# The second layer's feed-forward branch as one local-attention pass by token and one gated-MLP pass

### Which function is being tuned?

```python
x = x + s0 * silu(moe(LN(x)))                  # layer 0, not touched
xn = LN(x)
s = gated_delta_attention(xn)                  # layer 1, not touched
g = silu(L1_ffn(xn))                           # the branch that changes
out = x + s * g

def layer(x, ...):                             # L1_ffn is two of these
    h = shift_token(x)                         # second half of the features from the token before
    q, k, v = split(h @ wqkv)                  # 1024 x 1536; 8 heads of 64
    q, k = l2norm(q) * qs, l2norm(k) * ksc
    q, k = rotary_xpos(q, k)
    # windows of 512 queries; keys of the own and the previous window, i-512 <= j <= i
    o = softmax(8 * q @ k.T, masked) @ v
    x = x + o @ wo                             # 512 x 1024
    h = layernorm(shift_token(x)) * lg + lb
    a, g = split(h @ w1 + b1)                  # 1024 x 5460
    return x + (a * gelu(g)) @ w2 + b2         # 2730 x 1024
```

### What was edited?

The branch is written anew with explicit semaphores and instruction orders by engine. The attention pass has 128 tokens on the partitions for projections, norm and rotation, then turns q and k on TensorE; step n of its loop projects token block n+5, turns block n+4, takes the scores and the weighted sums of a pair of heads of a 512-token window, and takes the output projection of block n-6. There are 32 such pairs and 32 blocks for each layer, and 43 steps with those in which the loop fills and drains. The mask is cut with affine_select on GpSimd from the blocks on the diagonal alone, the softmax's sum is a column of ones in v, the swapped copy of the projections is gone, and q, k and v stay in SBUF. The shift by one token is in the addresses of the loads. The MLP pass normalises by token (bn_stats) while the matmuls of the window before run, turns the result on TensorE, and in the second layer forms the silu with Tanh and writes x1 + s1 * silu itself; the last stage is gone. The weights come in the order in which SBUF holds them. The diff, cut to its core (waits and set-up are left out where a line is only "..."):

```diff
-def emit_l1ffn(b: Bld, xn1_bf, silg_d):
-    ...
-def emit_final_combine(b: Bld, x1, s1, silg, out):
-    ...
+def ffn_fills(w):
+    if w == 0:
+        return [[(f, 128 * f, 512)] for f in range(4)]
+    mid = [[(4 * w - 5 + f, 0, 128 * f), (4 * w + f, 128 * f, 512)] for f in range(1, 4)]
+    return [[(4 * w, 0, 512)]] + mid + [[(4 * w - 1, 0, 512)]]
+def ffn_blocks(w, j):
+    own = [(f, 4 * w + f) for f in range(j + 1)]
+    if w == 0:
+        return own
+    return own + [(i + 1, 4 * w - 4 + i) for i in range(j, 4)]
+def emit_ffn_attn(b: Bld, l, xp_bf, xres_d, xatt_p, zero_rows):
+    ...
+        def scores(n, f):
+            w, p = divmod(n, 4)
+            F = fill0(n) + f
+            if f == 0 and p == 0:
+                eng.wait_ge(dv_qt.sem, dv_qt.at(4 * w + 4))
+                eng.wait_ge(ac_kt.sem, ac_kt.at(4 * w + 4))
+            if F >= 2:
+                eng.wait_ge(ac_x.sem, ac_x.at(F - 1))
+            for kc, lo, hi in ffn_fills(w)[f]:
+                for hh in range(2):
+                    ps = slice(64 * hh, 64 * hh + 64)
+                    inst = nc.tensor.matmul(
+                        Sb[F % 2][:, 512 * hh + lo:512 * hh + hi],
+                        kT[(kc // 4) % 3][ps, 512 * p + 128 * (kc % 4):512 * p + 128 * (kc % 4) + 128],
+                        qT[w % 2][ps, 512 * p + lo:512 * p + hi], start=True, stop=True)
+            inst.then_inc(pe_s.sem, 1)
+        def project(c, kind):
...
+            for kc in range(8):
+                inst = nc.tensor.matmul(rbank(u)[:], xT[w % 2][:, 512 * kc + 128 * j:512 * kc + 128 * j + 128],
+                                        wqkv[:, 1536 * kc + 512 * kind:1536 * kc + 512 * (kind + 1)],
+                                        start=(kc == 0), stop=(kc == 7))
...
+        def pv(n, half):
...
+            for j in (2 * half, 2 * half + 1):
+                blocks = ffn_blocks(w, j)
+                for hh in range(2):
+                    o0 = 65 * (2 * (j % 2) + hh)
+                    for i, (f, kc) in enumerate(blocks):
+                        s0 = 1024 * f + 512 * hh + 128 * j
+                        v0 = 520 * (kc % 16) + 65 * (2 * p + hh)
+                        inst = nc.tensor.matmul(Ob[:, o0:o0 + 65], P[n % 2][:, s0:s0 + 128], vr[:, v0:v0 + 65],
+                                                start=(i == 0), stop=(i == len(blocks) - 1))
+            inst.then_inc(pe_pv.sem, 1)
...
+        for n in range(FIRST, LAST):
+            c, ct, m, mt = n + 5, n + 4, n - 6, n - 5
+            if 0 <= n < NPAIR:
+                scores(n, 0)
+                scores(n, 1)
+            if 0 <= c < NT:
+                project(c, 0)
+            if 1 <= n <= NPAIR:
+                pv(n - 1, 0)
+            if 0 <= c < NT:
+                project(c, 1)
+            if 0 <= ct < NT:
+                eng.wait_ge(dv_f.sem, dv_f.at(2 * ct + 2))
+                if n - 6 >= 0:
+                    eng.wait_ge(ac_ot.sem, ac_ot.at(n - 5))
+                for kind in range(2):
+                    for p in range(4):
+                        inst = nc.tensor.transpose(Xb[:, 512 * kind + 128 * p:512 * kind + 128 * (p + 1)],
+                                                   nrm[kind][:, 128 * p:128 * (p + 1)], identb[:])
+                inst.then_inc(pe_t.sem, 1)
+            if 0 <= m < NT:
+                wo_half(m, 0)
+            if 0 <= n < NPAIR:
+                scores(n, 2)
+                scores(n, 3)
+            if 1 <= n <= NPAIR:
+                pv(n - 1, 1)
+            if 0 <= m < NT:
+                wo_half(m, 1)
+            if 4 <= n < NPAIR:
+                scores(n, 4)
+            if 0 <= c < NT:
+                project(c, 2)
+            if 0 <= mt < NT:
+                w, j = divmod(mt, 4)
+                eng.wait_ge(dv_n.sem, dv_n.at(2 * (4 * w + 4)))
+                eng.wait_ge(ac_kt.sem, ac_kt.at(min(ct + 1, NT)))
+                if mt >= 1 and ct >= NT:
+                    eng.wait_ge(ac_ot.sem, ac_ot.at(mt))
+                for p in range(4):
+                    inst = nc.tensor.transpose(Xb[:, 128 * p:128 * (p + 1)],
+                                               osb[w % 2][:, 512 * j + 128 * p:512 * j + 128 * (p + 1)], identb[:])
+                inst.then_inc(pe_to.sem, 1)
...
+        def expo(n, f):
...
+            eng.activation(P[n % 2][:, 1024 * f:1024 * (f + 1)].rearrange("p (h x) -> p h x", h=2)[:, :, lo:512],
+                           Sb[F % 2][:].rearrange("p (h x) -> p h x", h=2)[:, :, lo:512], AF.Exp,
+                           bias=bnd[:, 0:1], scale=8.0).then_inc(ac_x.sem, 1)
+        def unload(c, kind):
...
+            r = rbank(("qk"[kind], c))
+            eng.activation(sq[kind][:], r[:], AF.Square).then_inc(ac_sq.sem, 1)
+            eng.activation(raw[kind][:], r[:], AF.Copy).then_inc(ac_raw.sem, 1)
...
+        for n in range(FIRST, LAST):
+            c, ct, mt = n + 5, n + 4, n - 5
+            if 0 <= n < NPAIR:
+                expo(n, 0)
+                expo(n, 1)
+            if 0 <= c < NT:
+                unload(c, 0)
+                unload(c, 1)
+            if 0 <= ct < NT:
+                eng.wait_ge(pe_t.sem, pe_t.at(ct + 1))
+                eng.wait_ge(dv_qt.sem, dv_qt.at(ct + 1))
+                w, j = divmod(ct, 4)
+                eng.activation(kT[w % 3][:].rearrange("p (g x) -> p g x", g=4)[:, :, 128 * j:128 * (j + 1)],
+                               Xb[:, 512:1024].rearrange("p (g x) -> p g x", g=4), AF.Copy).then_inc(ac_kt.sem, 1)
+            if 0 <= n < NPAIR:
+                expo(n, 2)
+            if 0 <= c < NT:
+                eng.wait_ge(dv_red.sem, dv_red.at(2 * c + 2))
+                if c > 0:
+                    eng.wait_ge(dv_f.sem, dv_f.at(2 * c))
+                eng.activation(lnr[:], red[:], AF.Ln).then_inc(ac_ln.sem, 1)
+                eng.wait_ge(ac_ln.sem, ac_ln.at(c + 1))
+                eng.activation(rst[:], lnr[:], AF.Exp, scale=-0.5).then_inc(ac_r.sem, 1)
+            if 0 <= n < NPAIR:
+                expo(n, 3)
+            if 4 <= n < NPAIR:
+                expo(n, 4)
+            if 0 <= c < NT:
+                eng.wait_ge(pe_v.sem, pe_v.at(c + 1))
+                if c == 0:
+                    eng.wait_ge(dv_bnd.sem, dv_bnd.at(6))
+                v0 = 520 * (c % 16)
+                eng.activation(vr[:, v0:v0 + 520].rearrange("p (h x) -> p h x", h=8)[:, :, 0:64],
+                               rbank(("v", c))[:].rearrange("p (h x) -> p h x", h=8), AF.Copy).then_inc(ac_v.sem, 1)
+            if 0 <= mt < NT:
+                eng.wait_ge(pe_to.sem, pe_to.at(mt + 1))
+                eng.activation(oT[mt % 2][:], Xb[:, 0:512], AF.Copy).then_inc(ac_ot.sem, 1)
...
+        def turn(c, kind):
...
+            eng.tensor_tensor(t1[kind][:].rearrange("p (h x) -> p h x", h=8), x3, cs.broadcast_to([128, 8, 64]), ALU.mult)
+            u3 = t2[kind][:].rearrange("p (h x) -> p h x", h=8)
+            eng.tensor_tensor(u3[:, :, 0:32], x3[:, :, 32:64], sn[:, :, 0:32].broadcast_to([128, 8, 32]), ALU.mult)
+            eng.tensor_tensor(u3[:, :, 32:64], x3[:, :, 0:32], sn[:, :, 32:64].broadcast_to([128, 8, 32]),
+                              ALU.mult).then_inc(dv_t.sem, 1)
+            eng.wait_ge(ac_sq.sem, ac_sq.at(2 * c + 1 + kind))
+            eng.tensor_reduce(red[:, 8 * kind:8 * kind + 8], sq[kind][:].rearrange("p (h x) -> p h x", h=8),
+                              AX.X, ALU.add).then_inc(dv_red.sem, 1)
...
+        for n in range(FIRST, LAST):
+            c, ct, m = n + 5, n + 4, n - 6
+            if 0 <= c < NT:
+                turn(c, 0)
+            if 1 <= n <= NPAIR:
+                norm(n - 1, 0)
+            if 0 <= c < NT:
+                turn(c, 1)
+            if 0 <= ct < NT:
+                w, j = divmod(ct, 4)
+                eng.wait_ge(pe_t.sem, pe_t.at(ct + 1))
+                eng.tensor_copy(qT[w % 2][:].rearrange("p (g x) -> p g x", g=4)[:, :, 128 * j:128 * (j + 1)],
+                                Xb[:, 0:512].rearrange("p (g x) -> p g x", g=4)).then_inc(dv_qt.sem, 1)
+            if 0 <= m < NT:
+                resid(m, 0)
+            if 1 <= n <= NPAIR:
+                norm(n - 1, 1)
+            if 0 <= m < NT:
+                resid(m, 1)
+            if 0 <= c < NT:
+                scale(c, 0)
+                scale(c, 1)
...
+        def cut(n, lo, cnt, own):
+            sgn = 1 if own else -1
+            for f in range(lo, lo + cnt):
+                s = 1024 * f + (0 if own else 1024)
+                v = P[n % 2][:, s:s + 1024].rearrange("p (h x) -> p h x", h=2)[:, :, 128 * f:128 * f + 128]
+                inst = eng.affine_select(v, v, [[0, 2], [sgn, 128]], ALU.is_ge, 0.0, base=0, channel_multiplier=-sgn)
+            return inst
+        for n in range(FIRST, LAST):
+            c = n + 5
+            if 0 <= n < NPAIR:
+                F = fill0(n)
+                eng.wait_ge(ac_x.sem, ac_x.at(F + 2))
+                inst = cut(n, 0, 2, True)
```

(209 more changed lines are left out.)

1012 lines of the change are left out of this document (358 added, 654 removed).

### What did one profiled run look like?

One profiled execution on the slowest core, in us unless ns is written; L12 is line 12 of the kernel. 1 busy time (PEld: TensorE's weight loads), 2 busy tenths in 40 slices (PEclk: granted clock), 3 DMA queues, 4 the chain that ended last, 5 costly groups with the idle time before them and its releaser, 6 DMA issues.

```text
span 18915.4 us, 160075 instructions; the slowest of 8 cores (18740.4 to 18915.4 us)
## 1 busy us (share of the span) xinstructions
PE 10070.7 (53%) x46439; PEld 3867.6 (20%) x46920; DVE 6372.6 (34%) x11993; ACT 3730.0 (20%) x7153; POOL 2638.0 (14%) x2993
## 2 busy tenths in 40 slices
PE   1121212137772243433478556688687767877871
PEld 0111111112220010111166422111133221112330
DVE  5434343443335233332355403322222232222222
ACT  0111111111110212112144302233211223331110
POOL 0101010100000000000045300144200002440000
PEclk8555555568886566666699877755698876557785
DMA  3010101023334100000044221111200111111003
GB/s 88 22 41 23 40 20 43 20 43 69 69 72 140 23 25 10 24 13 21 21 99 95 74 68 43 31 39 38 69 34 23 52 34 40 44 57 39 14 20 127
DMA packets 1082333, 882.19 MB, mean 47 GB/s; under 512 B 767860, under 2 KB 903572, under 8 KB 1079188
## 3 DMA queue, kind: packets, MB, share of 16 engines
q1 hardware_dynamic: 946580, 543.57, 11.5%
q0 software_dynamic: 134912, 328.34, 6.3%
HBM read 478.99 MB, written 302.51 MB: 41 GB/s over the span
## 4 chain that ended last, share of the span: by engine, by line
PE 48%; DVE 21%; issue 9%; ACT 7%; DMA 7%; SPq 6%; POOL 2%; DVEq 1%; another core or an unknown queue 0%; ACTq 0%; POOLq 0%; PEldq 0%
PE ffc_pA L2412 4%; PE ffc_pY L2440 3%; PE ffc_pG L2420 3%; PE a_psQ L1707 3%; PE ffa_pP L2001 3%; DVE a_rrow L942 3%; PE a_psW L1712 2%; PE ffb_pO L2183 2%; DVE a_phs L841 2%; PE ffb_pD L2185 2%; PE ffb_pS L2197 2%; SPq L2487 2%; POOL ffb_p L2209 2%; PE ffa_pQ L2021 1%; PE ffb_pBc L2147 1%
## 5 line engine op out<-in xcount | busy, mean ns | idle before, releaser
L2209 POOL TENSOR_TENSOR ffb_p<-ffb_e,ffb_mask 128x512 bf16<-128x512 bf16 x960 | 1094.5, 1152 | 964.1 <-ACT ffb_e L2203 522.9
L2412 PE MATMUL ffc_pA<-ffc_hn,ffc_w 128*128 128x512 bf16 x2752 | 721.7, 406 | 304.4 <-DVE ffc_hn L2399 301.2
L855 POOL TENSOR_TENSOR a_phkt<-a_qk 128x256 bf16<-128x256 bf16 x512 | 376.3, 768 | 3164.1 <-ACTq L204 3164.1
L894 PE MATMUL a_psM<-a_qf,a_kf 16*128 16x128 bf16 x512 | 142.6, 278 | 1147.8 <-DMA a_phqf<-a_phq 1147.8
L2183 PE MATMUL ffb_pO<-ffb_p,ffb_v 128*64 128x512 bf16 x960 | 597.0, 622 | 293.5 <-POOL ffb_p L2209 269.1
L2201 DVE TENSOR_SCALAR ffb_cl<-ffb_pS 128x512 f32<-128x512 f32 x624 | 430.0, 691 | 955.2 <-PE ffb_pS L2197 561.3
L2420 PE MATMUL ffc_pG<-ffc_hn,ffc_w 128*128 128x512 bf16 x2752 | 706.4, 399 | 4.0
L2440 PE MATMUL ffc_pY<-ffc_m,ffc_w 128*128 128x512 bf16 x2768 | 656.7, 401 | 34.3 <-DVE ffc_m L2428 31.1
L916 PE MATMUL a_psBC<-a_rrowbf,a_ones 1*64 1x128 bf16 x512 | 143.2, 280 | 922.5 <-DVE a_rrowbf L943 922.5
L2428 DVE SCALAR_TENSOR_TENSOR ffc_m<-ffc_pA,ffc_b,ffc_gl 128x512 bf16<-128x512 f32 x352 | 264.1, 750 | 1096.0 <-ACT ffc_gl L2425 1052.7
L2197 PE MATMUL ffb_pS<-ffb_q,ffb_k 64*128 64x512 bf16 x960 | 544.6, 594 | 111.0 <-ACT ffb_e L2206 65.6
(11 more groups left out here) (394 smaller groups left out, 19921.5 us busy)
## 6 DMA issues: line engine op xcount, KB each, us to landing
moe_w<-l_w POOLq DMA_DIRECT2D x64, 1024.0 KB, 13.9
ln_x<-x SPq DMA_DIRECT2D x64, 512.0 KB, 3.6
a_phq<-a_phs SPq DMA_DIRECT2D x64, 512.0 KB, 3.4
f_xatt<-ffb_xo POOLq DMA_DIRECT2D x128, 256.0 KB, 2.3
ffc_w<-f_w SPq DMA_DIRECT2D x2, 11264.0 KB
ffc_x<-f_xatt SPq DMA_DIRECT2D x72, 256.0 KB, 4.5
xn_bf<-ln_o POOLq DMA_DIRECT2D x64, 256.0 KB, 2.3
s<-a_s POOLq DMA_DIRECT2D x32, 512.0 KB, 2.9
```

The source lines that it names most:

```text
L2209: msk = seq.step("gpsimd", lambda eng, am=am, ma=ma: eng.tensor_tensor(psb[am][:], ebf[am][:], maskb[:, 512 * ma:512 * (ma + 1)], ALU.mult ...
L2412: ii = nc.tensor.matmul(psA[pb2][:], w1sb[:, 5632 * kc + 128 * pc:5632 * kc + 128 * pc + 128], hn[:, 512 * kc:512 * (kc + 1)], start=(kc = ...
```

### What were the times without the change?

| | us |
|---|---|
| median of 2 runs | 19030.29 |
| the runs | 18884.14, 19176.44 |
| span of the profiled execution (slowest core) | 18915.4 |
| spans of its cores | 18740.4 to 18915.4 |
| busy: TensorE / VectorE / ScalarE / GpSimd | 10070.7 / 6372.6 / 3730.0 / 2638.0 |

### Faster or slower?

Faster: a run takes 23.3% less time than it did.

The changed kernel takes 14437.45 us (median of two runs, 14377.39 and 14497.51) where 19030.29 stood: a ratio of 0.767, 95% interval 0.750 to 0.784. The profiled execution took 14496.0 us on its slowest core, against 18915.4, so 4419 us went.

The account below looks back on a forecast made before the run. No engine at its peak bound the old stages; new ones were sized by MLP matmuls and attention steps of four waiting engines. MLP 2240 plus attention 1310 make 3550 us for 7585, so 18,915 becomes 14,900, between 14,500 and 15,500.

Parts of the forecast that it names:

- no engine at its peak: Replaced stages, 7585 of 18915 us on the slowest core: none is held by an engine at its peak.
- The attention step: Attention pass: 17 us a step, four balanced engines waiting for one another in fixed orders; 32 steps make 545 us.
- 40 narrow matmuls and 12 turns: TensorE in an attention step: about 4 us as an estimate, beside 9.2 us of 512-column matmuls, 13 us together.
- The scores: Attention step: counted among 24 + 8 + 10 matmuls of 512 columns, 9.2 us at 219 ns each.
- Filling, draining and loads: Attention pass outside its 32 steps: filling, draining and first loads about 110 us, giving 655 per layer.
- The MLP's matmul: MLP pass: 245 ns a matmul, between 219 and 266; 4224 per layer make 1035 us.
- a denser stream would meet the lower clock: MLP pass: reason for taking 245 ns a matmul; a lower clock throughout would add 180 us.
- everything else in them: MLP pass beyond its matmuls: 25 us for turns, 60 us for first weights, first LN and drain; 1120 per layer.
- the forecast's sum of 14,880: Whole kernel: span of 18,915 us less a saving of about 4035, given as 14,900.
- The last stage's 385 us: MLP pass: LN, bias, silu and last sum run beside the matmuls, with no time of their own.
- The one way to a slower kernel: GpSimd selects in attention: about 11 us each instead of under one, step 90 us, kernel near 19,600; slower 0.01.

### Why was the prediction right in its direction and too high in its size?

**The main cause.** The four old projection and attention stages took 2111 and 2116 us a layer, and the new attention pass takes 505 and 510; that is 3212 of the 4419 us won on the slowest core. Most of it is overlap. With the same instructions, but with TensorE waiting behind each piece until the next engine had used it, the pass took 1594 and 1587 us: 1089 of the 1606 us a layer come back. Some 311 of them are TensorE's own busy time, which grew from 358 to 669 us as its granted clock fell from 0.91 to 0.55: the overlap pays twice, by hidden waits and by a TensorE that is kept busy and gets a higher clock. The remaining 517 are for everything else that differs between the old stages and the new pass run without overlap, such as less work and no trips of q, k and v through DRAM; no run takes these apart. (TensorE itself seldom waited for these trips: in the two old stages of the first layer once, for 13.4 us, for a load of k.) Leaving the dropped work out of the old kernel (swapped projections, mask products, most sums by matmul) won 346 us a layer, of which the mask on GpSimd alone won 200. So the work of no single engine bound the old stages, as the forecast said (no engine at its peak). That a chain through four engines did fits these runs, but the overlap was taken from the new pass alone; no run added overlap to the old stages.

**What the busy share hid.** The old attention stage had TensorE busy for 975 of 1234 us at a clock of 0.54. This looks like a bound and was none: without the mask product on GpSimd, and with nothing taken from TensorE, the stage fell to 1033. The Trainium skill ("Trainium Kernel Development and Optimization", Performance Expectations) warns that the busy time of matmuls says little about how near a kernel is to its limit and names the busy share of weight loads among the better ones. The traces agree: by its matmuls TensorE was busier in the old stage (79%) than in the new pass (358 of 505 us, 71%), but its weight loads were busy for 187 of 1234 us (15%) in the old stage and for 179 of 505 (35%) in the new pass.

**The attention step was mis-sized.** The forecast took 17 us a step, from 13 us of TensorE at full clock and some waiting. Most steps measure 13.32 us, of which about 2.7 are TensorE's waits, so 2.4 us of the error are TensorE's work and 1.3 its waits. The estimate of about 4 us for 40 narrow matmuls and 12 turns was twice too high: twenty narrow ones take 0.60 us and the turns 0.77 together, 2.0 in all. The scores were counted at 219 ns for each 512 columns, but the two heads of a pair run side by side on the two halves of the rows: 2048 columns take 0.54 us where one after another they would take 0.87. The Trainium skill ("TensorEngine Tiling (Array Packing)", Key Properties) says that different tiles of the array can run matmuls in parallel, and this trace agrees. With 3.7 us less in 64 steps, 236 us of the error are here. Filling, draining and loads were taken at 110 us a layer; 505 - 32 x 13.32 = 79 and 510 - 426 = 84 are left for them, another 57.

**The MLP's matmul was mis-sized.** The forecast took 245 ns for a matmul, between the 219 and 266 of the trace before, on the thought that a denser stream would meet the lower clock. That thought failed on the slowest core: the denser stream held 216 ns, at a granted clock of 0.97 and 0.95 in the two passes, close to the higher level of 2.4 GHz. At that pace the 4224 matmuls of a pass take 912 us in place of 1035, 245 us less in both passes; everything else in them, taken at 85 us each, measured 78 and 129, 37 us more. So the passes took 990 and 1041 us instead of 1120 each, 209 us less. This is in part the luck of the core: cores 2 and 3, whose stages ahead of the branch ended some 160 us earlier, met a granted clock of 0.81 and 263 ns a matmul late in the second pass, which took them 1113 to 1118 us, close to the forecast. Together the terms explain 504 us; the stages ahead of the branch gave 120 back, so the profiled time was 384 below the forecast's sum of 14,880.

**The hidden LN is smaller than it looks.** In the first windows of the old MLP, at 219 ns a matmul, a window took 171 us (13,623 to 13,794) of which 528 x 0.219 = 116 are matmuls, so LN and loads cost 55. The new window takes 117. But with the new LN moved behind the matmuls, and at the same pace of the matmuls, a window took 139 us in the first pass and 146 (where 119 stood) in the second: hiding it is worth 22 to 27 us. The rest of what a window lost, half of it or more, went otherwise. That the LN by token needs no sums and no spreading by matmul, and that its loads come early, are the likely reasons; no run takes them apart.

**The other terms.** The last stage's 385 us went for 51 us more in the second MLP pass, where the forecast had nothing: silu and sum run beside the matmuls nearly in full, and 27 of the 51 us are TensorE's longer wait for the first LN of the pass (74.6 us against 47.5). The one way to a slower kernel, selects of 11 us on GpSimd, was far off: a select takes 439 ns, well under the one microsecond that the forecast itself allowed.

### What carries over to other kernels?

When every engine is idle for a good part of a stage and TensorE's clock is low, look for the chain through the engines before counting work: here dropped work alone, in the old order, brought 346 us a layer, and the new pass loses 1089 when work of different blocks may no longer run side by side on the engines. Size such a step by the engine with the longest sum at full clock, and then read its own order for the one wait that is left. Cost narrow matmuls and pairs on half the rows by rows of that form; here a pro rata guess was twice too high.

### What was not expected of the hardware?

- An affine select on 128 x 256 bf16 took 439 ns on GpSimd, while a product of 128 x 512 bf16 took 1152 and one of 128 x 256 took 767.
- The MLP's granted clock was not lower for the denser stream in the first pass of the changed kernel: from 12,090 to 12,820 it was 0.97 to 1.00 on the eight cores. In the second it fell to 0.81 on cores 2 and 3 from 14,000 on, with no gap in the stream, and in the run with a gap of 23 us in each window some cores had 0.81 within their windows and others 1.00. What set it was not found.
- Taking some 480 matmuls out of the old projection stage left its length at 857 us (877 before) and lowered its clock from 0.77 to 0.63.
